# Four layer norms a graph: the normalisation itself on VectorE with mean and rstd, in place of ScalarE with scale and shift

**Profile.** How to read it: one execution, slowest core, us unless ns; L and a number is a source line. 1 busy time by engine, 2 the same in 40 slices (tenths; PEclk the granted TensorE clock), 3 DMA queues, 4 the chain that set the end, 5 groups by cost and what they waited for, 6 DMA issues and landing times. The chain is left out here.

```text
span 781.0 us, 16681 instructions
## 1 busy us (share of the span) xinstructions
PE 693.6 (89%) x5332; PEld 654.6 (84%) x5332; DVE 688.1 (88%) x1873; ACT 538.8 (69%) x1160; POOL 543.8 (70%) x777
## 2 busy tenths in 40 slices
PE   6778999989998999989999899998999899999984
PEld 5677888889887988878888888888888789889984
DVE  6668999979998999979999799998999899998652
ACT  5467777778776687757777677776877577776632
POOL 3667777868776787767778677776877677786431
PEclk7799999999999999999999999999999999999997
DMA  7001011111001111101111110111111010000000
GB/s 235 28 29 29 27 42 42 42 42 40 27 13 42 41 40 41 40 2 40 40 41 41 42 40 1 40 41 41 40 41 40 2 47 7 14 14 15 14 15 27
DMA packets 29060, 28.18 MB, mean 36 GB/s; under 512 B 2256, under 2 KB 28752, under 8 KB 29008
## 3 DMA queue, kind: packets, MB, share of 16 engines
q1 hardware_dynamic: 29008, 27.67, 11.0%
HBM read 19.27 MB, written 8.39 MB: 35 GB/s over the span
## 5 line engine op out<-in xcount | busy, mean ns | idle before, releaser
L470 ACT ACTIVATE x<-res,shift,rstd 128x256 f32<-128x256 f32 x256 | 140.4, 597 | 73.9 <-POOL shift L1014 34.4
L1005 POOL TENSOR_TENSOR res<-agg,x 128x512 f32<-128x512 f32 x32 | 52.1, 1629 | 87.5 <-ACT agg L616 87.5
L679 DVE BATCH_NORM_STATS2 stats<-res 128x6 f32<-128x256 f32 x256 | 95.3, 413 | 11.6 <-POOL res L1005 11.3
L616 ACT ACTIVATE agg<-agg 128x512 f32<-128x512 f32 x32 | 20.3, 635 | 84.4 <-DVE agg L881 84.4
L934 POOL TENSOR_TENSOR h2T_lo<-h2T_full,h2T_hi 128x512 fp32r<-128x512 f32 x32 | 44.9, 1402 | 43.5 <-ACT h2T_hi L465 43.5
L934 POOL TENSOR_TENSOR x_lo<-x_in,x_hi 128x512 fp32r<-128x512 f32 x32 | 64.7, 2021 | 3.2 <-DVE x_hi L669 3.2
L845 DVE SCALAR_TENSOR_TENSOR esum_terms<-gate,adj_in 128x256 f32<-128x256 f32 x64 | 55.8, 906 | 0.0
L290 PE MATMUL ps_l<-wg_hi,a2T_hi 128*128 128x256 f32 x128 | 38.9, 304 | 17.7 <-DVE a2T_lo L673 17.7
L831 DVE SCALAR_TENSOR_TENSOR link_terms<-adj_in,eye 128x256 f32<-128x256 f32 x64 | 53.9, 881 | 0.0
L866 DVE SCALAR_TENSOR_TENSOR res<-pre_relu,x 128x512 f32<-128x512 f32 x32 | 48.4, 1512 | 1.1
L290 PE MATMUL ps_l<-w_hi,ExT_hi 128*128 128x256 f32 x128 | 42.5, 332 | 6.8 <-DVE ExT_lo L673 6.8
(11 more groups left out here) (170 smaller groups left out, 3341.5 us busy)
## 6 DMA issues: line engine op xcount, KB each, us to landing
x_in<-in_x_dram SPq DMA_DIRECT2D x32, 256.0 KB, 2.7
adj_in<-in_adj_dram SPq DMA_DIRECT2D x32, 256.0 KB, 3.0
out_dram<-x SPq DMA_DIRECT2D x32, 256.0 KB, 3.0
w_raw<-in_L_gnn_W_dram SPq DMA_DIRECT2D x3, 256.0 KB, 6.8
wc_raw<-in_L_gnn_W_dram SPq DMA_DIRECT2D x1, 512.0 KB, 6.3
w_raw<-in_L_gnn_w_dram SPq DMA_DIRECT2D x1, 256.0 KB, 2.7
wg_raw<-in_L_gnn_W_dram SPq DMA_DIRECT2D x1, 256.0 KB, 7.2
b_rows<-in_L_gnn_b_dram SPq DMA_DIRECT2D x2, 128.0 KB, 4.8
```

The lines of the kernel that those rows point to most:

```text
L470: ins = act.activation(dst[:, rt, :], res[n][:, rt, :], ACT.Identity, bias=shift[n][:, rt:rt + 1], scale=rstd[n][:, rt:rt + 1])
L616: act.activation(agg[:], agg[:], ACT.Tanh).then_inc(agg_tanh, 1)
L679: ins = dve.bn_stats(stats[n][:, rt, :], res[n][:, rt, :])
L1005: pool.tensor_tensor(res[2][:], agg[:], x2[slot % 2][:], ALU.add).then_inc(res_ok[2], 1)
```

**Old kernel.**

- median of three runs: 780.71 us (779.9 to 782.68)
- span of the profiled execution: 781.0 us
- VectorE (DVE) busy: 688.1 us, 88%, 1873 instructions
- TensorE matmuls (PE) busy: 693.6 us, 89%, 5332 instructions
- GpSimd (POOL) busy: 543.8 us, 70%, 777 instructions
- ScalarE (ACT) busy: 538.8 us, 69%, 1160 instructions
- VectorE idle before bn_stats, until GpSimd's res[2] is there: 11.3 us in 30 waits
- TensorE idle before the spread of s_col, until VectorE has it: 27.6 us in 26 waits

**Reference program.**

```python
def _layernorm(x, axis=-1, eps=1e-05):
    m = jnp.mean(x, axis=axis, keepdims=True)
    v = jnp.var(x, axis=axis, keepdims=True)
    return (x - m) / jnp.sqrt(v + eps)

# x: (32, 256, 256), adj: (32, 256, 256)
x = _layernorm(x + _L0_gnn_ref(x, adj, w, a))            # gated attention: A @ x @ w
x = _layernorm(x + _L1_gnn_ref(x, adj, W1, b1, W2, b2, W3, b3))  # three adj @ (x @ W) + b, relu between
x = _layernorm(x + _L2_gnn_ref(x, adj, W, b))            # tanh(norm(adj) @ (x @ W) + b)
x = _layernorm(x + _L3_gnn_ref(x, adj, W))               # relu(cat[x, adj @ x / deg] @ W.T)
```

**Modification.** GpSimd computes only var + eps and rstd. The tiles neg_mean and shift and the shift semaphores are gone. VectorE computes (res - mean) * rstd in one operation for each row block, two for each norm, and the four norms are put at new places of its list: norm 3 ends a step, norm 2 opens the next, norm 1 stands behind res[0], norm 0 behind the cast of x0. The aggregation of norm 2 moves from the start of the next step to the end of its own. ScalarE has no part in the norms any more.

```diff
@@ scalar
-            def apply_norm(n, dst, done):
-                for rt in range(NT):
-                    ins = act.activation(dst[:, rt, :], res[n][:, rt, :], ACT.Identity, bias=shift[n][:, rt:rt + 1],
-                                         scale=rstd[n][:, rt:rt + 1])
-                ins.then_inc(done, 1)
...
-                    act.wait_ge(shift_ok[1], g + 1)
-                    apply_norm(1, x2[slot % 2], x2_ok)
...
-                    act.wait_ge(shift_ok[0], g + 1)
-                    if live(g - 1):
-                        act.wait_ge(x1_lo, g)
-                        act.wait_ge(x1_b3_ok, g)
-                    apply_norm(0, x1, x1_ok)
...
-                    act.wait_ge(stored[slot], 16 * (q - 1) + 1)
-                    act.wait_ge(shift_ok[3], g + 1)
-                    apply_norm(3, x4[slot], x4_ok)
...
-                    act.wait_ge(shift_ok[2], g + 1)
-                    apply_norm(2, x3[slot % 2], x3_ok)
@@ vector
+            def apply_norm(n, dst, done):
+                for rt in range(NT):
+                    ins = dve.tensor_scalar(dst[:, rt, :], res[n][:, rt, :], mean_var[n][:, rt, 0:1],
+                                            rstd[n][:, rt:rt + 1], ALU.subtract, ALU.mult)
+                ins.then_inc(done, 1)
@@ vector, start of a step (graph t-4)
-                    dve.wait_ge(stats_ok[2], g + 1)
-                    norm_mean_var(2)
+                    dve.wait_ge(rstd_ok[2], g + 1)
+                    apply_norm(2, x3[slot % 2], x3_ok)
@@ vector, behind res[0] (graph t-3)
+                    dve.wait_ge(rstd_ok[1], g + 1)
+                    apply_norm(1, x2[slot % 2], x2_ok)
@@ vector, behind the cast of x0 (graph t-1)
+                    dve.wait_ge(rstd_ok[0], g + 1)
+                    if live(g - 1):
+                        dve.wait_ge(x1_hi, g)
+                        dve.wait_ge(x1_b3_ok, g)
+                    apply_norm(0, x1, x1_ok)
@@ vector, end of a step
                     norm_stats(2, g)
+                    dve.wait_ge(stats_ok[2], g + 1)
+                    if live(g - 1):
+                        dve.wait_ge(x3_ok, g)
+                    norm_mean_var(2)
+                if live(t - 4):
+                    g, slot = t - 4, (k - 4) % RING
+                    dve.wait_ge(stored[slot], 16 * (q - 1) + 1)
+                    dve.wait_ge(rstd_ok[3], g + 1)
+                    apply_norm(3, x4[slot], x4_ok)
@@ gpsimd, for each of the four norms (here norm 1)
                     pool.tensor_tensor(var_eps[1][:], mean_var[1][:, :, 1], eps2[:], ALU.add).then_inc(var_ok[1], 1)
-                    pool.tensor_tensor(neg_mean[1][:], zero2[:], mean_var[1][:, :, 0], ALU.subtract)
                     pool.wait_ge(var_ok[1], g + 1)
                     if live(g - 1):
                         pool.wait_ge(x2_ok, g)
                     pool.tensor_tensor(rstd[1][:], var_eps[1][:], minus_half2[:], ALU.pow).then_inc(rstd_ok[1], 1)
-                    pool.wait_ge(rstd_ok[1], g + 1)
-                    pool.tensor_tensor(shift[1][:], neg_mean[1][:], rstd[1][:], ALU.mult).then_inc(shift_ok[1], 1)
```

More of the change, by code:

```diff
@@ L119, in resnorm_gnn_stack @@
         var_eps = [sb(f"var_eps{n}", [NT]) for n in range(4)]
-        neg_mean = [sb(f"neg_mean{n}", [NT]) for n in range(4)]
         rstd = [sb(f"rstd{n}", [NT]) for n in range(4)]
-        shift = [sb(f"shift{n}", [NT]) for n in range(4)]
         ps_s, ps_adj, ps_ex, ps_l0, ps_l1, ps_l1b, ps_l2, ps_u = (
@@ L166, in resnorm_gnn_stack @@
         rstd_ok = [sem(f"rstd_ok{n}") for n in range(4)]
-        shift_ok = [sem(f"shift_ok{n}") for n in range(4)]
         N_BIASES = 2 + 2 * NT
@@ L513, in step @@
                     copy(adjT_full[slot % 2][:], ps_adj[:], adjT_ok)
-                if live(t - 3):
-                    g, slot = t - 3, (k - 3) % RING
-                    act.wait_ge(shift_ok[1], g + 1)
-                    apply_norm(1, x2[slot % 2], x2_ok)
                 if live(t - 2):
@@ L544, in step @@
                     act.activation(gate[:], gate_leaky[:], ACT.Exp, scale=8.0).then_inc(gate_ok, 1)
-                if live(t - 1):
-                    g, slot = t - 1, (k - 1) % RING
-                    act.wait_ge(shift_ok[0], g + 1)
-                    if live(g - 1):
-                        act.wait_ge(x1_lo, g)
-                        act.wait_ge(x1_b3_ok, g)
-                    apply_norm(0, x1, x1_ok)
                 if live(t - 4):
@@ L646, in step @@
                     copy(ExT[0][:], ps_ex[:], ExT_hi)
-                if live(t - 4):
-                    g, slot = t - 4, (k - 4) % RING
-                    act.wait_ge(stored[slot], 16 * (q - 1) + 1)
-                    act.wait_ge(shift_ok[3], g + 1)
-                    apply_norm(3, x4[slot], x4_ok)
-                if live(t - 3):
-                    g, slot = t - 3, (k - 3) % RING
-                    act.wait_ge(shift_ok[2], g + 1)
-                    apply_norm(2, x3[slot % 2], x3_ok)
             act.wait_ge(w_in["w0"], 32)
@@ L746, in step @@
                     if live(g - 1):
-                        dve.wait_ge(shift_ok[1], g)
+                        dve.wait_ge(x2_ok, g)
                     norm_mean_var(1)
@@ L767, in step @@
                     ins.then_inc(res_ok[0], 1)
+                if live(t - 3):
+                    g, slot = t - 3, (k - 3) % RING
+                    dve.wait_ge(rstd_ok[1], g + 1)
+                    apply_norm(1, x2[slot % 2], x2_ok)
                 if live(t - 4):
@@ L784, in step @@
                     if live(g - 1):
-                        dve.wait_ge(shift_ok[0], g)
+                        dve.wait_ge(x1_ok, g)
                     norm_mean_var(0)
@@ L804, in step @@
                     copy(x0[0][:], x_in[slot][:], x0_hi)
+                if live(t - 1):
+                    g, slot = t - 1, (k - 1) % RING
+                    dve.wait_ge(rstd_ok[0], g + 1)
[3 more added lines that the diff above has]
+                    apply_norm(0, x1, x1_ok)
                 if live(t - 3):
@@ L901, in step @@
                     dve.wait_ge(stats_ok[3], g + 1)
+                    if live(g - 1):
+                        dve.wait_ge(x4_ok, g)
                     norm_mean_var(3)
@@ L963, in step @@
                     pool.tensor_tensor(var_eps[0][:], mean_var[0][:, :, 1], eps2[:], ALU.add).then_inc(var_ok[0], 1)
-                    pool.tensor_tensor(neg_mean[0][:], zero2[:], mean_var[0][:, :, 0], ALU.subtract)
                     pool.wait_ge(var_ok[0], g + 1)
@@ L968, in step @@
                     pool.tensor_tensor(rstd[0][:], var_eps[0][:], minus_half2[:], ALU.pow).then_inc(rstd_ok[0], 1)
-                    pool.wait_ge(rstd_ok[0], g + 1)
-                    pool.tensor_tensor(shift[0][:], neg_mean[0][:], rstd[0][:], ALU.mult).then_inc(shift_ok[0], 1)
                     pool.wait_ge(links_ok, g + 1)
@@ L1009, in step @@
                     pool.tensor_tensor(var_eps[3][:], mean_var[3][:, :, 1], eps2[:], ALU.add).then_inc(var_ok[3], 1)
-                    pool.tensor_tensor(neg_mean[3][:], zero2[:], mean_var[3][:, :, 0], ALU.subtract)
                     pool.wait_ge(var_ok[3], g + 1)
                     pool.tensor_tensor(rstd[3][:], var_eps[3][:], minus_half2[:], ALU.pow).then_inc(rstd_ok[3], 1)
-                    pool.wait_ge(rstd_ok[3], g + 1)
-                    pool.tensor_tensor(shift[3][:], neg_mean[3][:], rstd[3][:], ALU.mult).then_inc(shift_ok[3], 1)
                 if live(t - 3):
@@ L1018, in step @@
                     pool.tensor_tensor(var_eps[2][:], mean_var[2][:, :, 1], eps2[:], ALU.add).then_inc(var_ok[2], 1)
-                    pool.tensor_tensor(neg_mean[2][:], zero2[:], mean_var[2][:, :, 0], ALU.subtract)
                     pool.wait_ge(var_ok[2], g + 1)
@@ L1023, in step @@
                     pool.tensor_tensor(rstd[2][:], var_eps[2][:], minus_half2[:], ALU.pow).then_inc(rstd_ok[2], 1)
-                    pool.wait_ge(rstd_ok[2], g + 1)
-                    pool.tensor_tensor(shift[2][:], neg_mean[2][:], rstd[2][:], ALU.mult).then_inc(shift_ok[2], 1)
             pool.memset(eye[:], 0.0).then_inc(eye_cleared, 1)
```

**Forecast.** VectorE was taken to bound each step: 2.0 + 1.0 + 0.7, less 0.35 us idle and some overlap, about 2.8 us a step. Over some 30 steps 84 us, less about 4 in filling and draining: 860 us, range 815 to 900.

**Effect.** The kernel now needs 13.2% more time.

| | before | after |
|---|---|---|
| median of six runs | 780.75 us (779.9 to 782.68) | 886.0 us (881.4 to 887.8) |
| ratio to before | | 1.132, 95% interval 1.129 to 1.136 |
| span of the profiled execution | 781.0 us | 879.6 us |

The kernel is 105 us slower. The page of the kernel after: span, then busy time of each engine with its share and its number of instructions.

The account below looks back on a forecast made before the run.

Parts of the forecast that it names:

- VectorE bounds, ScalarE and GpSimd don't: Steady step: VectorE, busy 21.60 of 22.17 us, sets its length; work taken from ScalarE and GpSimd gains nothing.
- Eight operations at 0.2 to 0.35 us, 2.0 us a step in the sum: VectorE's eight added 128x256 norm operations: 1.6 to 2.8 us a step, entered as 2.0.
- Stalls beside GpSimd add 1.0 us a step: Norm 1 and perhaps norm 0 stall beside long GpSimd operations, about 1 us; norm 2 only takes over deg_floor's wait.
- Norm 2 waits for its rstd, 0.7 us, less 0.35 us of present idle time: At the step's start VectorE newly idles roughly 0.7 us for norm 2's rstd; 0.35 us of present idle is deducted.
- Filling and draining give back about 4 us through a shorter chain: Outside the steady steps, the shorter chain through one norm saves about 4 us in all.
- The way to the other side, stalls shrinking by about 4 us a step: VectorE's four long stalls beside less loaded GpSimd shrink, ending near 774 us; faster was given 0.08.
- some overlap: Unsized deduction from the added time of a step, bringing the sum to about 2.8 us.

**Why the prediction was right in the time, and where its sum was wrong.**

The measured outcome: 886.0 us against 780.75 us, ratio 1.132 (1.129 to 1.136). The prediction was 860 us with a range of 815 to 900 us, slower with a chance of 0.89. The main cause of the 105 us: VectorE sets the length of every step, and the change gives it eight more operations of 0.325 us. Put as pure extra work into the kernel before, at the same four places, writing scratch and waiting for nobody, they alone take it to 832.8 us (ratio 1.064), 51 us or half of the loss. The other half is what the real norms add to that. Norms on VectorE that don't wait for rstd, and are otherwise placed as in the change, take 851.2 us, so 35 us of it go with the waits for rstd; the last 18 us were not separated. Moving norm 2 alone behind s_terms, with its wait, gave 28 us, but part of that is the same wait. Between the profiled executions of the changed kernel and of the one with pure extra work lie 45.5 us: 34.8 in 24 steady steps (25.84 against 24.39 us), 4.3 in the last three full steps and 6.4 in filling and draining.

In what follows, a stall is time by which VectorE's operations take longer than the same operation undisturbed, most of it beside operations of GpSimd; all figures a step are means over the 24 steady steps. Point by point:

- **VectorE bounds, ScalarE and GpSimd don't** (said from a step of 22.17 us with VectorE busy for 21.60 us). Right. ScalarE lost 113 us of busy time and GpSimd 80 us, and the kernel didn't get faster. From the other side: each norm operation issued twice in the changed kernel, behind the signal of the first, took 960.2 us, 74 us more for 256 operations.
- **Eight operations at 0.2 to 0.35 us, 2.0 us a step in the sum.** The range held the value, the sum took too low a one: 0.325 us from start to start, 2.57 us a step.
- **Stalls beside GpSimd add 1.0 us a step.** This step failed, in sign. The mechanism was right: norm 2 takes 1.66 us beside h1T_lo, norm 1 takes 1.69 us where it meets adjT_lo, undisturbed norms take 0.74 us, and deg_floor fell from 1.27 to 0.15 us. All four norms together stall for 1.20 us a step. But msg_lo was also newly hit (1.92 us for a pair that took 0.88 us), and the second halves of link_terms and esum_terms, 1.52 and 1.50 us before, fell to 0.42 us, since both lists moved against each other; that alone is 2.0 us a step less. All stalls together went from 4.96 to 4.24 us a step: 0.72 us less, not 1.0 more. The prediction counted the new meetings and only one of the three that would go. How little a single meeting tells is shown by the kernel in which three of GpSimd's operations were held until VectorE had passed: norm 1 fell to 0.73 us and msg_lo to 0.89 us, eT_full rose to 1.48 us and both halves of esum_terms to 1.53 and 1.48 us, the stalls summed to 4.44 us a step, and the kernel took 882.0 us.
- **Norm 2 waits for its rstd, 0.7 us, less 0.35 us of present idle time.** The wait is there (0.58 us in an ordinary step, 0.44 us on average). The 0.35 us that were to be given back, before bn_stats until GpSimd's res[2] is there, stayed at 0.35 us a step. What the prediction overlooked is that norm 2 stands ahead of s_terms, for which TensorE waits. TensorE's idle time there went from 0.5 us to 3.0 us in an ordinary step. In 22 of 24 steps its granted clock then fell, in the stretch looked at to 0.50 (1.2 GHz), where the kernel before had 1.00, and the twelve products for res[0] started up to 0.21 us apart instead of 0.12 us. VectorE, with deg_floor's stall no longer lying between ExT_lo and res[0], came there too early and idled 0.98 us a step instead of 0.19 us. Norm 2 moved behind s_terms and ExT_lo took this to 0.08 us, all idle time to 1.10 us, and the kernel to 858.1 us. Norms that don't wait for rstd but stay where they are kept it at 0.91 us, with TensorE idle for 2.36 us before s_col: norm 2's own two operations still stand there, and s_terms stood still beside h1T_lo in its place.
- **This idle time is not its own price.** In the two steps that kept the full clock res[0] didn't wait, but norm 1 then met adjT_lo and took 1.69 us; in the next step to one of them, at the low clock, res[0] waited 1.28 us, norm 1 came behind adjT_lo and took 0.73 us. The first step took 25.54 us, the second 25.63 us. So in an ordinary step the low clock itself costs about 0.1 us. In three of the 24 steps norm 0 also met x_lo (1.63 us from start to start instead of 0.65), and the step was 0.2 to 0.4 us longer; whether the low clock brings that about isn't shown. With norm 2 moved, norm 1's pair likewise went from 0.91 to 1.55 us a step.
- **Filling and draining give back about 4 us through a shorter chain.** Wrong in sign: up to s_terms of the fifth graph 8.0 us more, behind the last s_terms 7.7 us more. In the draining the wait for rstd accounts for it: without that wait it was 94.5 us, against 102.9 with it and 95.2 before the change. In the filling the kernel with pure extra work was already 6.3 us longer than the one before, and norms without the wait for rstd gave back 4.5 of the 8.0 us; the parts overlap and were not isolated further.
- **The way to the other side, stalls shrinking by about 4 us a step.** They shrank by 0.72 us.

So the nearness of 860 us to the result owes something to luck. Over the 27 full steps the change cost 82.9 us, where the sum had 84 for some 30 steps, since too much stall cancelled too little for the operations and for idle time. The sum also took off 0.55 us a step for some overlap that it read from no row. Most of the 26 us that 860 is too low is in filling and draining, which were 16 us longer and not 4 us shorter; the rest is that the spans of the two profiled executions lie 98.6 us apart and the medians 105 us.

How much of each norm: with norms 0 and 3 alone on VectorE the kernel took 809.3 us (ratio 1.035), 27 us for half of the operations; norms 1 and 2 make the other 78 us.

The Trainium skill, "SBUF — State Buffer", "Who interferes with whom", states that VectorE and GpSimd share one pair of ports under an exclusive lock, held for the whole instruction, and that a VectorE instruction takes it in a two-port mode or with two inputs in SBUF. The trace agrees for msg_lo, esum_terms and eT_full, which have two inputs in SBUF and stand still until the GpSimd operation has ended, and for a1T_lo, which reads one of its inputs from PSUM and keeps its 0.68 us in the middle of eT_lo:

```profile
432.73 0.68 DVE L639 TENSOR_TENSOR a1T_lo<-ps_l,a1T_hi 128x512 fp32r<-128x512 f32 x1
...
432.52 1.44 POOL L931 TENSOR_TENSOR eT_lo<-eT_full,eT_hi 128x512 fp32r<-128x512 f32 x1 [0.26 <-ACT eT_hi L462]
```

The norms, with one tensor and two per-partition scalars as inputs, stand still as well (1.66 instead of 0.74 us); whether they do so by a two-port mode no run here shows.

The Trainium skill, "TensorE: Matmul & The Clock Gate", "Part 1: The HAM clock gate", states that the clock has two levels, 1.2 and 2.4 GHz, and follows how busy the engine has been. The trace agrees: granted 0.50 behind 2.99 us of idle time, 1.00 behind 0.49 us. The length of one gap doesn't decide it, though: at 415.8 us of the changed kernel 2.98 us of idle time were followed by products at full speed.

**What to carry to other kernels.**

Before moving work to an engine, subtract its busy time from the length of one steady step: with 0.6 us free on VectorE and 2.6 us of work to be put there, relief of 3.5 us on ScalarE and 2.5 us on GpSimd, which had slack, is worth nothing. Then ask what stands behind the new operation in the fixed order: an operation that must wait, put ahead of one that another engine waits for, passes its wait on, and if that engine is TensorE, it may come back as a lower clock. Idle time that appears this way is not yet its price: look what the engine would have run into without it. Stalls between two engines that share a resource are to be summed over a whole step; a single one that appears or goes tells little, as they move when the lists shift.

**What the runs showed of the hardware.**

- A subtract-and-multiply on VectorE with two per-partition scalars, 128x256 in fp32 from SBUF to SBUF, takes 0.325 us from start to start, while the cast of twice the elements, 128x512, has 0.33 us: per element it is half as fast as the cast.
- VectorE's total stall beside GpSimd hardly follows GpSimd's load: with GpSimd's busy time down from 543.8 to 463.7 us the stalls went from 4.96 to 4.24 us a step, and with it at 541.0 us (the kernel with the pure extra work) they were 4.26 us.
- Once in four steps, as often as the hardware loop turns, VectorE idles 2.3 to 2.5 us with no releaser in the profile, before and after alike; TensorE then waits 2.8 to 3.0 us for s_col even in the kernel before, its granted clock over the products behind was 0.50 to 0.72 there, and VectorE idled 0.4 to 1.2 us before res[0].
- With the same 2.97 to 3.03 us of idle time before the same instruction, TensorE's granted clock over the twelve products behind ranged from 0.50 to 1.00 among the steps of the changed kernel; behind 0.4 to 0.6 us of idle time it was 1.00 in every steady step of the kernel before.
